# Two cross-attention layers and an MLP: the second layer's context loaded with its channels on the partitions

### What does this kernel compute?

```python
def layer0(x, ctx):                       # per batch: x [100, 512], ctx [361, 512]
    a = layer_norm(ctx, gamma, beta)
    Q, K, V = x @ Wq.T, a @ Wk.T, a @ Wv.T
    out = attention(Q, K, V, mask, scale=32 ** -0.5)
    return x + tanh(gate) * (out @ Wo.T)

def layer1(x, ctx):
    q = layer_norm(x, ln1_w, ln1_b) @ q_w + q_b
    k, v = ctx @ k_w + k_b, ctx @ v_w + v_b
    h = attention(q, k, v, mask) @ cproj_w + cproj_b + x
    y = layer_norm(h, ln2_w, ln2_b)
    return h + gelu(y @ fc_w + fc_b) @ proj_w + proj_b
```

### What was edited?

A second host layout of the context, `ctxT`, has for each batch and each chunk of 128 channels the 363 padded context rows side by side. For the batches of the second layer it is loaded into the same SBUF memory as `ctx_in`, as `ctx_cols` [128, 4, 363]. ScalarE and VectorE make the high and low parts from `ctx_cols`; TensorE makes no context transposes in the second layer. The load waits until the low part of the last chunk of the batch before is made.

```diff
--- before.py
+++ after.py
@@ -171,7 +171,9 @@
         k_bias, v_bias = sb("k_bias", [128, C]), sb("v_bias", [128, C])
         gate = sb("gate", [128, 1])
 
-        ctx_in = sb("ctx_in", [KR, KT, D])
+        ctx_any = sb("ctx_in", [128, KT * D])
+        ctx_in = ctx_any[0:KR, :].rearrange("p (k d) -> p k d", k=KT)
+        ctx_cols = ctx_any[:, 0:C * SP].rearrange("p (c s) -> p c s", c=C)
         x_in = sb("x_in", [T, D])
         ctx_st, ctx_mv = sb("ctx_st", [KR, KT, 6]), sb("ctx_mv", [KR, KT, 2])
         ctx_rs, ctx_nm = sb("ctx_rs", [KR, KT]), sb("ctx_nm", [KR, KT])
@@ -289,8 +291,12 @@
                 if n.real:
                     at_least(sp, mask_ready, n.n)
                 if m.real:
-                    at_least(sp, cT_made, C * n.n + C)
-                    sp.dma_start(ctx_in[:, :, :], a["ctx"][bass.ds(m.b, 1), :, :, :].rearrange("o k p d -> p (o k) d")).then_inc(ctx_loaded, 16)
+                    if m.layer == 0:
+                        at_least(sp, cT_made, C * n.n + C)
+                        sp.dma_start(ctx_in[:, :, :], a["ctx"][bass.ds(m.b, 1), :, :, :].rearrange("o k p d -> p (o k) d")).then_inc(ctx_loaded, 16)
+                    else:
+                        at_least(sp, cT_made if n.layer == 0 else cT_done, C * n.n + C)
+                        sp.dma_start(ctx_cols[:, :, :], a["ctxT"][bass.ds(m.b, 1), :, :, :].rearrange("o c p s -> p (o c) s")).then_inc(ctx_loaded, 16)
                 if n.real:
                     sp.dma_start(mask8[:, :], a["mask"][bass.ds(n.b, 1), :].broadcast_to([T, S])).then_inc(mask_loaded, 16)
                 if s.at == -2:
@@ -441,7 +447,10 @@
                             act.wait_ge(mlp_start.consts_in, 16 * 4)
                         mlp_start.turned_to_hi(act, side, 0, T_AT[h])
                     for c in chunks_at(n, h):
-                        act.wait_ge(cT_made, C * n.n + c + 1)
+                        if n.layer == 0:
+                            act.wait_ge(cT_made, C * n.n + c + 1)
+                        elif c == 0:
+                            act.wait_ge(ctx_loaded, 16 * (n.n + 1))
                         if c == 0:
                             at_least(act, k_made, G * n.n)
                             at_least(act, v_made, KT * n.n)
@@ -449,7 +458,7 @@
 
                             act.activation(cT_hi[:, c, 0:SP], chunk_bank(n, c)[:, 0:SP], ACT.Identity, bias=ctx_b[:, c:c + 1], scale=ctx_g[:, c:c + 1]).then_inc(cT_hi_done, 1)
                         else:
-                            act.copy(cT_hi[:, c, 0:SP], chunk_bank(n, c)[:, 0:SP]).then_inc(cT_hi_done, 1)
+                            act.copy(cT_hi[:, c, 0:SP], ctx_cols[:, c, :]).then_inc(cT_hi_done, 1)
                     if n.real and h == QT_AT:
                         act.wait_ge(qT_made, n.n + 1)
                         at_least(act, q_stacked, 16 * PARTS * n.n)
@@ -519,7 +528,7 @@
                                 dve.wait_ge(cT_done, C * n.n + c - 1)
                             dve.tensor_scalar(c32[:, c % 2, 0:SP], chunk_bank(n, c)[:, 0:SP], ctx_g[:, c:c + 1], ctx_b[:, c:c + 1], ALU.mult, ALU.add).then_inc(c32_done, 1)
                         else:
-                            dve.tensor_tensor(cT_lo[:, c, 0:SP], chunk_bank(n, c)[:, 0:SP], cT_hi[:, c, 0:SP].bitcast(F32), ALU.subtract).then_inc(cT_done, 1)
+                            dve.tensor_tensor(cT_lo[:, c, 0:SP], ctx_cols[:, c, :], cT_hi[:, c, 0:SP].bitcast(F32), ALU.subtract).then_inc(cT_done, 1)
                     if n.real and h == QT_AT + 1:
                         dve.wait_ge(qT_hi_done, n.n + 1)
                         dve.tensor_tensor(qT_lo[:, :, :], side[:, 0:G * T].rearrange("p (c t) -> p c t", c=G), qT_hi[:, :, :].bitcast(F32), ALU.subtract).then_inc(qT_done, 1)
@@ -702,22 +711,22 @@
                         else:
                             pe.wait_ge(mlp_start.y32_done, T_AT[h])
                         mlp_start.turn(pe, side, 0, T_AT[h])
-                    for c in chunks_at(n, h):
+                    for c in chunks_at(n, h) if n.layer == 0 else ():
                         if c == 0:
-                            if n.layer == 0:
-                                pe.wait_ge(ctx_scaled, KT * (n.n + 1))
-                            else:
-                                pe.wait_ge(ctx_loaded, 16 * (n.n + 1))
+                            pe.wait_ge(ctx_scaled, KT * (n.n + 1))
                             pe.wait_ge(xT_done, n.n + 1)
                         elif n.at != 0:
-                            pe.wait_ge(c32_done if n.layer == 0 else cT_done, C * n.n + c)
+                            pe.wait_ge(c32_done, C * n.n + c)
                         for k in range(KT):
                             last = pe.transpose(chunk_bank(n, c)[:, k * KR:(k + 1) * KR], ctx_in[:, k, c * 128:(c + 1) * 128], ident[0:KR, 0:KR])
                         last.then_inc(cT_made, 1)
                     if n.real and h == QT_AT:
                         pe.wait_ge(q_done, n.n + 1)
 
-                        pe.wait_ge(c32_done if n.layer == 0 else cT_done, C * n.n + C)
+                        if n.layer == 0:
+                            pe.wait_ge(c32_done, C * n.n + C)
+                        else:
+                            pe.wait_ge(xT_done, n.n + 1)
                         for g in range(G):
                             last = pe.transpose(side[:, g * T:(g + 1) * T], q32[:, g * 128:(g + 1) * 128], ident[0:T, 0:T])
                         last.then_inc(qT_made, 1)
@@ -1107,7 +1116,7 @@
         return v.reshape(-1, G, GH, HD).transpose(0, 1, 3, 2).reshape(v.shape)
 
     named = {
-        "x": x, "ctx": ctx.reshape(B, KT, KR, D), "mask": np.asarray(mask_BxS2_bf1).view(np.uint8),
+        "x": x, "ctx": ctx.reshape(B, KT, KR, D), "ctxT": ctx.transpose(0, 2, 1).reshape(B, C, 128, SP), "mask": np.asarray(mask_BxS2_bf1).view(np.uint8),
         "w0q": by_dim(np.asarray(w[l0 + "Wq"]).T), "w0k": by_dim(np.asarray(w[l0 + "Wk"]).T), "w0v": np.asarray(w[l0 + "Wv"]).T,
         "w0o": np.asarray(w[l0 + "Wo"]).T, "g0": columns(w[l0 + "ln_gamma"]), "b0": columns(w[l0 + "ln_beta"]), "gate": w[l0 + "gate"],
         "w1q": by_dim(w[l1 + "q_w"]), "w1k": by_dim(w[l1 + "k_w"]), "w1v": w[l1 + "v_w"], "w1o": w[l1 + "cproj_w"],
```

### Where does the old version spend its time?

One profiled execution on the slowest core, in us unless ns is written; L12 is line 12 of the kernel. 1 busy time (PEld: TensorE's weight loads), 2 busy tenths in 40 slices (PEclk: granted clock), 3 DMA queues, 4 the chain that ended last, 5 costly groups with the idle time before them and its releaser, 6 DMA issues. The chain is left out here.

```text
span 1512.3 us, 33051 instructions
## 1 busy us (share of the span) xinstructions
PE 1440.7 (95%) x10880; PEld 1252.7 (83%) x10880; DVE 906.7 (60%) x2844; ACT 880.9 (58%) x2219; POOL 248.3 (16%) x291
## 2 busy tenths in 40 slices
PE   5799999999999998999999999999979799999998
PEld 4688888888888887888888888888868599999998
DVE  4576777777777767676666666666647543222312
ACT  4576777767767666666666666666646454232322
POOL 2122222222222221122121111111111101010100
PEclk9899999999999998999999999999989699999999
DMA  7677777777677787677777767777775370202010
GB/s 191 115 125 119 114 124 122 122 122 118 112 122 124 129 164 148 120 117 128 121 119 120 114 112 120 119 119 118 119 151 81 66 195 21 66 1 65 0 44 23
DMA packets 110623, 163.78 MB, mean 108 GB/s; under 512 B 14510, under 2 KB 75950, under 8 KB 110558
## 3 DMA queue, kind: packets, MB, share of 16 engines
q1 hardware_dynamic: 110558, 162.93, 61.1%
HBM read 62.23 MB, written 9.83 MB: 48 GB/s over the span
## 5 line engine op out<-in xcount | busy, mean ns | idle before, releaser
L411 ACT ACTIVATE p<-p,p_min 100x361 f32<-100x361 f32 x512 | 306.6, 599 | 265.4 <-DVE p_min L509 263.1
L729 PE MATMUL turned<-ident,p 100*121 100x100 f32 x1536 | 255.0, 275 | 20.2 <-DVE p L567 20.1
L509 DVE CUSTOM_DVE_ANT_0 p<-scores,mask_add 100x361 f32<-100x361 f32 x512 | 264.8, 517 | 8.3 <-PE scores L672 8.3
L729 PEld LDWEIGHTS turned<-ident,p 100*121 100x121 f32 x1536 | 220.7, 188 | 55.4 <-DVE p L567 29.9
L506 DVE RECIPROCAL p_rec<-p_sum 100x1 f32<-100x1 f32 x512 | 82.2, 161 | 280.9 <-PE scores L672 269.6
L463 ACT COPY pT<-turned 121x300 f32<-121x300 f32 x512 | 209.3, 409 | 64.5 <-PE turned L729 63.5
L567 DVE TENSOR_SCALAR p<-p,p_rec 100x361 f32<-100x361 f32 x512 | 245.4, 479 | 0.0
L672 PE MATMUL scores<-k_st,q_st 96*100 96x362 f32 x512 | 201.7, 394 | 15.5 <-DMA k_st<-kT_lo 8.2
L613 PE MATMUL work<-turned_hi,wk_hi 128*128 128x362 f32 x512 | 171.6, 335 | 2.7 <-DVE wk_lo L486 2.7
L613 PE MATMUL work<-turned_lo,wk_hi 128*128 128x362 f32 x512 | 171.2, 334 | 0.0
L613 PE MATMUL work<-turned_hi,wk_lo 128*128 128x362 f32 x512 | 170.2, 332 | 0.0
(11 more groups left out here) (161 smaller groups left out, 2940.2 us busy)
## 6 DMA issues: line engine op xcount, KB each, us to landing
k_st<-kT_hi SPq DMA_DIRECT2D x256, 181.0 KB, 5.8
ctx_in<-in_ctx SPq DMA_DIRECT2D x32, 726.0 KB
k_st<-kT_lo SPq DMA_DIRECT2D x128, 181.0 KB, 6.9
q_st<-qT_hi SPq DMA_DIRECT2D x64, 200.0 KB, 5.4
q_st<-qT_lo SPq DMA_DIRECT2D x32, 200.0 KB, 5.4
hidden<-x_out SPq DMA_DIRECT2D x32, 200.0 KB
stage<-in_fc_w SPq DMA_DIRECT2D x8, 512.0 KB, 7.4
x_in<-in_x SPq DMA_DIRECT2D x16, 200.0 KB
```

Source lines behind the costliest of these rows:

```text
L411: act.activation(p[:, h % 4, 0:S], p[:, h % 4, 0:S], ACT.Exp, bias=p_min[:, h % 4:h % 4 + 1], scale=-1.0, accum_out=p_sum[:, h % 4:h % 4 + ...
L509: dve.tensor_tensor_reduce(out=p[:, h % 4, 0:S], in0=scores[0:T, h % 2, 0:S], in1=mask_add[:, s.odd, :], scale=-SCALE, scalar=BIG, op0=ALU ...
L729: last = pe.transpose(turned[0:KR, hh % 2, k * T:(k + 1) * T], p[:, hh % 4, k * KR:(k + 1) * KR], ident[0:T, 0:T])
```

### What were the times without the change?

| what | us |
|---|---|
| median of 3 runs | 1506.97 |
| lowest and highest run | 1505.94, 1510.51 |
| span of the profiled execution, first to last instruction | 1512.3 |
| TensorE matmuls busy in it | 1440.7 (95%) |
| VectorE busy | 906.7 (60%) |
| ScalarE busy | 880.9 (58%) |
| GpSimd busy | 248.3 (16%) |
| mean granted TensorE clock | 0.980 |

### What happened to the run time?

The edit saved 1.2% of the run time.

| | before | after |
|---|---|---|
| median, 4 runs each, us | 1508.74 | 1492.03 |
| lowest and highest, us | 1505.94, 1510.99 | 1488.98, 1495.03 |
| span of the profiled execution, us | 1512.3 | 1490.7 (its time 1492.56) |
| mean granted TensorE clock | 0.980 | 0.982 |

The ratio is 0.988, 95% interval 0.9858 to 0.9903: 14.6 to 21.4 us faster, 16.7 by the medians. The two profiled executions differ by more, 21.6 us. By the slots' starts 14.9 us of that lie in slots 16 to 28, 1.9 us ahead of slot 1, and 4.2 us in slot 14. There the old trace has a stretch of 6.8 us at half the granted clock that the new one lacks (in slot 29 the new one has 7.5 us of it against 4.2), so that part is not counted as an effect of the change.

The account below looks back on a forecast made before the run. The prediction took TensorE to bound the kernel where the change acts: 4 x 0.31 x 16 = 19.8 us of transposes removed, less 2 us of waiting for p, gave 1489 us, 18 us less, range 1484 to 1500 us.

Parts of the forecast that it names:

- The main cause: TensorE's stream, second layer: four groups of three context transposes in each of 16 batches removed, 0.31 us each, 19.8 us.
- ScalarE's wait: Before the second layer's context splits: ScalarE no longer waits for TensorE's turn, but that wait did not hold the end.
- The durations of the splits: ScalarE's and VectorE's context splits, reading SBUF instead of the side bank: taken as unchanged at 462 and 532 ns.
- The 2 us taken off: Head step 3 of a slot: without its transposes TensorE sometimes waits for p, losing 2 us of the gain.
- The step on the moved load: Context load issued one head later, in 1,452-byte rows: over 20 us before first use, a few us' delay shows nowhere.
- the premise that TensorE alone sets the end: Where the change acts, TensorE bounds the kernel; the other engines have slack on average.
- The way to the other side: Longer load delays q and k stacking past slot start: 2 us a slot, 32 us, 1519 us; slower: chance 0.05.

### Why was the prediction right, and where it was not?

The kernel became 16.7 us faster (1508.74 to 1492.03 us, ratio 0.988, interval 0.9858 to 0.9903). The forecast was 1489 us, 18 us less, with a range of 1484 to 1500.

**The main cause was named and sized rightly: TensorE's stream in a slot of the second layer lost the time of the context transposes.** The forecast took 0.31 us of the stream for each of four groups of transposes in 16 batches, 19.8 us. In the trace the four head steps in which the groups stood (3, 5, 6 and 7) became 1.21 us shorter together, 19.4 us over 16 slots. The changed kernel with transposes of a constant put back at these steps, which nobody reads or waits for, took 1508.80 us, just what the kernel before takes (ratio 1.0002, interval 0.9985 to 1.0018).

**That ScalarE's wait did not count was right.** It had stood 20.1 us for the turned chunks between 700 and 1250 us. With a wait of this kind put back and no transposes the kernel took 1491.52 us. The durations of the splits, which the forecast took as unchanged, went from 462 to 483 ns on ScalarE and from 532 to 535 ns on VectorE.

**The 2 us taken off had the wrong reason.** They were to be lost at step 3, where TensorE would wait for p. Step 3 kept its 0.31 us in full (1.71 to 1.40 us), and TensorE's wait for p hardly grew (13.7 and 14.3 us). In slots 17 to 28 only 0.06 us of the 1.21 was lost, most of it at step 12; what else parts 16.7 from 19.8 us is inside the interval of the measurement.

**The step on the moved load failed, and with it the premise that TensorE alone sets the end.** The forecast said that the load has over 20 us until its first use, and that a delay of a few us shows nowhere. The use of its own data was not the one that mattered. The mask is issued behind it and lands behind it; GpSimd waits for the mask and makes the reciprocal deviation of the next x after it, VectorE waits for that to scale x, and TensorE needs VectorE for p. The traces show this chain ending head step 12 in the kernel before already (3.40 us against 2.33 in the first layer). With every load of slots 16 to 28 doubled the changed kernel took 1549.90 us; with GpSimd's two blocks in the other order, so that neither the transfers nor GpSimd's work on the mask holds VectorE, it took 1476.26 us, and step 12 2.33 us.

**So the sum came out by an offset that the forecast did not see; that part was luck.** The load is issued after the last VectorE split and not after the last transpose. From the slot's start that is 17.46 us before and 17.80 after, although the steps ahead of it had become 1.2 us shorter: about 1.5 us later against the work. The chain from its issue to VectorE's scale of x shrank from 9.54 to 8.05 us, 1.5 us less. Had it kept its length, the scale would have come at 27.34 us, later than the 27.00 of before, and the slot would have gained nothing; this is an estimate worked out from these figures. The run with idle transposes shows the two in balance, as it has the late issue and the quick landing and takes the time of before. The changed kernel with its load cut into one of 121 and one of 7 partitions shows what a slower landing does: 1563.53 us.

**Why it lands sooner** was missed, as the forecast looked at bytes and row length. The old load goes to 121 partitions, and from 1.0 to 4.0 us behind its issue the DMA engines are 60% busy and move 147 GB/s; the new one goes to 128, and there they are 92% busy and move 244 GB/s. The length of the rows does not explain it: with one run of 5,808 bytes a partition in place of four of 1,452 the kernel took 1491.21 us. The Trainium skill, page "DMA: Bandwidth & Descriptors", section "Why a DMA increments its semaphore by 16 and not by 1", says that a transfer is spread over the largest number of engines up to 16 that divides the slowest dimension of both its source and its destination. By that rule the estimate is 11 engines for 121 partitions and 16 for 128. The trace agrees in these shares, and in the cut load, whose larger part of 121 partitions shows 68% and 167 GB/s. No run varied the partitions alone, so this cause is supported and not isolated.

**The way to the other side** was looked for at the wrong place: a longer load pushing the stacking of q and k past the slot's start, 32 us. Even with the load doubled no scores waited for the stacking; the harm came at step 12, through the mask.

### What carries over to other kernels?

Work taken out of TensorE's stream pays in full only if every other chain that ends the period moves with it; here a transfer's issue hung on the same steps. A transfer's slack is not the time until its own data is used: it is that of the most urgent thing queued behind it. Compare the steps of one layer with the same steps of another; the one that differs (3.40 against 2.33 us) points to the wait that a total hides.

### What did the runs show of the hardware?

- From 1.0 to 4.0 us behind its issue, a load of 726 KB to 128 partitions ran at a DMA share of 92% and 244 GB/s, and one to 121 partitions at 60% and 147 GB/s.
- Rows of 1,452 and of 5,808 bytes came out alike (1492.03 and 1491.21 us).
- Behind TensorE's longest stalls its granted clock fell from 1.0 to 0.5 (2.4 to 1.2 GHz). In the kernel with the cut load TensorE stood idle for 3.37 us in one slot, and the clock was 0.5 for 6.8 us from near the end of that stall; in step 12 and the start of step 13 there it was busy 4.63 of 8 us at a mean of 0.81. From 700 to 1100 us the clock averaged 0.93 in that kernel and 0.94 with the doubled load, against 1.00 in the changed kernel, whose step 12 is 2.5 to 3.2 us shorter. Such a stall cost more than its own length: VectorE's scale of x came 3.0 and 2.4 us later, and steps 12 and 13 together grew by 4.9 and 4.2 us.
